# Mixture of experts: result rows weighted as they leave the second product and summed in memory by an adding scatter

**Profile.** One profiled execution on the slowest core, in us unless ns is written; L12 is line 12 of the kernel. 1 busy time (PEld: TensorE's weight loads), 2 busy tenths in 40 slices (PEclk: granted clock), 3 DMA queues, 4 the chain that ended last, 5 costly groups with the idle time before them and its releaser, 6 DMA issues. The chain is left out here.

```text
span 1295.5 us, 32530 instructions
## 1 busy us (share of the span) xinstructions
PE 1143.1 (88%) x11271; PEld 978.5 (76%) x11271; DVE 984.0 (76%) x1749; ACT 848.7 (66%) x1676; POOL 619.9 (48%) x865
## 2 busy tenths in 40 slices
PE   4599999999999999999872359999999999999865
PEld 4478788877776777776452259999999999999843
DVE  2458888888899888888744958888888887888545
ACT  2245565555566666665540169999999998999645
POOL 3004655556445545445434525544554555455258
PEclk9679999999999999999875579999999999999988
DMA  5777788778778877877200377766776677677175
GB/s 126 169 172 165 179 178 177 173 183 178 174 188 183 171 188 186 168 179 168 45 17 19 130 243 239 247 227 216 245 244 219 225 248 232 204 247 243 46 221 178
DMA packets 144389, 234.51 MB, mean 181 GB/s; under 512 B 21280, under 2 KB 114976, under 8 KB 138144
## 3 DMA queue, kind: packets, MB, share of 16 engines
q1 hardware_dynamic: 132512, 203.77, 59.6%
q0 software_dynamic: 10048, 28.85, 6.7%
q10 hardware_dynamic: 1728, 0.53, 0.2%
HBM read 175.98 MB, written 56.39 MB: 179 GB/s over the span
## 5 line engine op out<-in xcount | busy, mean ns | idle before, releaser
L430 ACT ACTIVATE probs<-t_bank 128x768 f32<-128x768 f32 (+1 forms) x256 | 235.2, 919 | 226.1 <-PE t_bank L719 122.5
L1408 DVE TENSOR_TENSOR wl<-w_raw,wh 128x512 fp32r<-128x512 f32 x312 | 215.4, 692 | 23.6 <-ACT wh L1374 2.7
L1374 ACT ACTIVATE wh<-w_raw 128x512 fp32r<-128x512 f32 x312 | 198.8, 639 | 6.6 <-PEq L968 6.6
L542 DVE TENSOR_REDUCE maxima<-s_bank 128x4 f32<-128x1024 f32 x128 | 156.0, 1219 | 42.2 <-PE s_bank L682 41.6
L1450 PE MATMUL h_bank<-xh,wh 128*128 128x256 f32 x624 | 180.5, 289 | 1.5 <-DVE xl L1412 1.5
L375 POOL TENSOR_TENSOR ot_lo<-ot,ot_hi 128x256 fp32r<-128x256 f32 x64 | 45.4, 728 | 279.2 <-ACT ot_hi L500 279.2
L1402 DVE TENSOR_TENSOR hl<-h,hh 128x256 fp32r<-128x256 f32 x312 | 133.0, 426 | 60.4 <-ACT h L1364 55.3
L1450 PE MATMUL h_bank<-xl,wh 128*128 128x256 f32 x624 | 177.2, 284 | 0.0
L1450 PE MATMUL h_bank<-xh,wl 128*128 128x256 f32 x624 | 176.7, 283 | 0.0
L1432 PE MATMUL y_bank<-wh,hl 128*128 128x256 f32 x624 | 176.0, 282 | 0.0
L1432 PE MATMUL y_bank<-wh,hh 128*128 128x256 f32 x624 | 175.5, 281 | 0.4 <-DVE hl L1402 0.4
(11 more groups left out here) (270 smaller groups left out, 2871.6 us busy)
## 6 DMA issues: line engine op xcount, KB each, us to landing
w_raw<-in_L_xattn_e_w_dram SPq DMA_DIRECT2D x78, 1024.0 KB, 5.4
q_stack<-qk_bounce SPq DMA_DIRECT2D x64, 256.0 KB, 4.5
k_stack<-qk_bounce SPq DMA_DIRECT2D x64, 256.0 KB, 7.5
qk_bounce<-q_hi SPq DMA_DIRECT2D x64, 128.0 KB
qk_bounce<-q_lo SPq DMA_DIRECT2D x64, 128.0 KB
qk_bounce<-k_hi SPq DMA_DIRECT2D x64, 128.0 KB
qk_bounce<-k_lo SPq DMA_DIRECT2D x64, 128.0 KB
q_stack<-qk_bounce SPq DMA_DIRECT2D x64, 128.0 KB, 4.8
```

The source lines that it names most:

```text
L430: a.activation(probs[g % 2][:, 2 * (p % 2):2 * (p % 2) + 2].rearrange("p h a s -> p h (a s)")[:, :, 0:cols], t_bank[:, :].rearrange("p (h ...
L542: v.tensor_reduce(maxima[s][:, :, half, :, i].rearrange("p q c -> p c q"), s_bank[:, :].rearrange("p (c q k) -> p c q k", c=2, q=ST), axis ...
L1374: a.activation(piece(wh[near.parity], j), piece(w_raw[near.parity], j), ACT.Copy).then_inc(act_w, 1)
L1408: v.tensor_tensor(piece(wl[near.parity], j), piece(w_raw[near.parity], j), piece(wh[near.parity], j).bitcast(F32), ALU.subtract).then_inc( ...
```

**Starting point.**

| what | us |
|---|---|
| median of 3 runs (1296.03 to 1303.0) | 1302.01 |
| the profiled execution, its span | 1297.35, 1295.5 |
| first and last write of `y_rows` (39 blocks) start | 775.8, 1224.8 |
| load of `x2_sb` issued, four pieces from | 748.4 |
| second gather for the first block issued (start), its rows used | 747.8, 756.0 |
| issue to landing of a gather of x2 rows, median | 3.0 |
| last scatter starts, first load of `combine` starts, its rows used | 1227.6, 1234.2, 1238.4 |
| aggregation of one row set in `combine` (128x2 from 128x6) | 0.165 |

**Task.**

```python
x = layernorm(x + attn(x, x, x, causal), g1, b1)
x = layernorm(x + attn(x, ctx, ctx), g2, b2)
# _moe, on the T = 4096 rows of x
router_weights = softmax(xf @ rw + rb)
topw, topi = top_k(router_weights, 2)
topw = softmax(topw)
combine = zeros((T, E)).at[arange(T)[:, None], topi].add(topw)
h = gelu(einsum('td,edf->etf', xf, w1) + b1[:, None, :])
eo = einsum('etf,efd->etd', h, w2) + b2[:, None, :]
x = layernorm(x + einsum('etd,te->td', eo, combine), g3, b3)
```

**Change tried.** The cross items store their rows a second time, in token order, to a tensor `total`. `route` also makes a table of the choice that each slot holds, and stores the weights as `by_choice`. In `experts` GpSimd gathers each slot's weight, VectorE multiplies each result row by it after the bias, and the scatter adds to `total` instead of writing to `by_token`; empty slots go to spare rows. `x2_sb` and `combine` are gone; `normalise_total` loads `total` in eight chunks of 512 KB, normalises and stores.

```diff
+                    if is_cross(norm):
+                        g.dma_start(total[S * (norm - B):S * (norm - B + 1)].rearrange("(t p) d -> p t d", p=P),
+                                    x_out[j][:, :, :]).then_inc(summed[j], 16)
...
# route
+            eng.wait_ge(weighed, 1)
+            eng.dma_start(by_choice.rearrange("(p n) w -> p (n w)", p=P), weight[:, :, :].rearrange("p n k -> p (n k)")).then_inc(weight_out, 16)
             eng.wait_ge(b1_stored, 16)
+            eng.wait_ge(weight_out, 16)
...
# experts, SyncE
-                if now.is_number(0):
-
-                    for q in range(4):
-                        eng.dma_start(x2_sb[:, q * NT // 4:(q + 1) * NT // 4, :].rearrange("p (b t) d -> p b t d", t=ST),
-                                      x2[q * B // 4:(q + 1) * B // 4].rearrange("b p t d -> p b t d")).then_inc(x2_back, 16)
...
# experts, GpSimd
-                far, was = c.block(2), c.block(-1)
+                far, now, was = c.block(2), c.block(0), c.block(-1)
+                if now.exists():
+
+                    wait(eng, ld_weight[now.parity], now.of_parity(16 * BT))
+                    g.tensor_copy(choice_now[now.parity][:, :], choice_of[:, bass.ds(now.number * BT, BT)]).then_inc(choice_copied, 1)
+                    wait(eng, dve_y, c.count(1, -2, 1))
+                    eng.wait_ge(choice_copied, c.count(1, 0, 1))
+
+                    g.tensor_tensor(carrier[:, :], choice_of[:, 0:1], choice_of[:, 1:2], ALU.add)
+                    for t in range(BT):
+                        g.indirect_dma_start(weight_now[now.parity][:, t:t + 1], None, by_choice,
+                                             bass.IndirectOffsetOnAxis(ap=choice_now[now.parity][:, t:t + 1], axis=0),
+                                             bounds_check=T * K - 1).then_inc(ld_weight[now.parity], 16)
                 if was.exists():
...
-                        g.indirect_dma_start(by_token, bass.IndirectOffsetOnAxis(ap=to_now[:, t:t + 1], axis=0),
-                                             y_rows[:, t, :], None, bounds_check=T * K + NBLK * BLK - 1).then_inc(y_stored, 16)
+                        g.indirect_dma_start(total, bass.IndirectOffsetOnAxis(ap=to_now[:, t:t + 1], axis=0),
+                                             y_rows[:, t, :], None, bounds_check=T + NBLK * BLK - 1,
+                                             compute_op=ALU.add).then_inc(y_stored, 16)
...
# experts, VectorE, after the bias
+                        last.then_inc(dve_biased, 1)
+                        eng.wait_ge(ld_weight[was.parity], was.of_parity(16 * BT, 16 * BT))
+                        eng.wait_ge(dve_biased, c.count(1, -1, 1))
+                        for t in range(BT):
+                            last = v.tensor_scalar(y_rows[:, t, :], y_rows[:, t, :], weight_now[was.parity][:, t:t + 1], None, ALU.mult)
                         last.then_inc(dve_y, 1)
...
# normalise_total in place of combine: R = 4, CH = 8, HR = 2
+            # SyncE
+            eng.dma_start(row[0][:, :, :], rows[0]).then_inc(landed[0], 16)
...
+            for c in range(1, CH):
+                eng.dma_start(row[c][:, :, :], rows[c]).then_inc(landed[c], 16)
+            for c in range(CH):
+                eng.wait_ge(biased, c + 1)
+                eng.wait_ge(biased_too, c + 1)
+                eng.dma_start(outs[c], o[c][:, :, :]).then_inc(stored, 16)
+            # GpSimd
+            for c in range(CH + 1):
+                if c < CH:
+                    eng.wait_ge(mean_d, c + 1)
+                    g.tensor_tensor(ve[c][:, :], mv[c][:, :, 1], eps[:, :], ALU.add).then_inc(ve_done, 1)
+                    g.tensor_tensor(minus[c][:, :], mv[c][:, :, 0], minus_one[:, :], ALU.mult)
+                    eng.wait_ge(ve_done, c + 1)
+                    g.tensor_tensor(rstd[c][:, :], ve[c][:, :], half[:, :], ALU.pow).then_inc(rs, 1)
+                    eng.wait_ge(rs, c + 1)
+                    g.tensor_tensor(shift[c][:, :], minus[c][:, :], rstd[c][:, :], ALU.mult).then_inc(shifted, 1)
+                if c >= 1:
+                    eng.wait_ge(gained, c)
+                    g.tensor_tensor(o[c - 1][:, 0:HR, :], o[c - 1][:, 0:HR, :], b_row[:, :].unsqueeze(1).to_broadcast(wide(HR)),
+                                    ALU.add).then_inc(biased, 1)
+            # ScalarE: o = row * rstd + shift, 4 x 128x256 a chunk, then normed
+            # VectorE
+            for c in range(CH + 1):
+                if c < CH:
+                    eng.wait_ge(landed[c], 16)
+                    for r in range(R):
+                        last = v.bn_stats(stats[c][:, r, :], row[c][:, r, :])
+                    last.then_inc(st_d, 1)
+                    eng.wait_ge(st_d, c + 1)
+                    for r in range(R):
+                        last = v.bn_aggr(mv[c][:, r, :], stats[c][:, r, :])
+                    last.then_inc(mean_d, 1)
+                if c >= 1:
+                    d = c - 1
+                    eng.wait_ge(normed, d + 1)
+                    v.tensor_tensor(o[d][:, :, :], o[d][:, :, :], g_row[:, :].unsqueeze(1).to_broadcast(wide(R)), ALU.mult).then_inc(gained, 1)
+                    eng.wait_ge(gained, d + 1)
+                    v.tensor_tensor(o[d][:, HR:R, :], o[d][:, HR:R, :], b_row[:, :].unsqueeze(1).to_broadcast(wide(R - HR)),
+                                    ALU.add).then_inc(biased_too, 1)
```

More of the change, by code:

```diff
@@ L80, in done_cross, with attention_program @@
     return min(max(it - B + 1, 0), B)
-def attention_program(nc, x, ctxt, sa, ca, ln1, ln2, router, tables, out):
+def attention_program(nc, x, ctxt, sa, ca, ln1, ln2, router, tables, out, total):
     stack = ExitStack()
@@ L180, in attention_program @@
         m_placed = [two(sem, f"m_placed{half}") for half in range(2)]
-        stored = two(sem, "stored")
+        stored, summed = two(sem, "stored"), two(sem, "summed")
         pe_xt, pe_ct, pe_q, pe_k, pe_v = sem("pe_xt"), sem("pe_ct"), sem("pe_q"), sem("pe_k"), sem("pe_v")
@@ L303, in _ @@
                 eng.wait_ge(stored[k], ITEMS // 2 * 16)
+                eng.wait_ge(summed[k], B // 2 * 16)
         @block.gpsimd
@@ L397, in _ @@
                     wait(eng, stored[j], 16 * (norm // 2))
+                    wait(eng, summed[j], 16 * max((norm - B) // 2, 0))
                     wait(eng, pe_x2t, done_cross(norm - 2))
@@ L921, in fill @@
         g.iota(self.choice[:, :, :], [[1, K], [K, NT]], base=1, channel_multiplier=0, allow_small_or_imprecise_dtypes=True)
-        g.iota(self.spare[:, :], [[P, NH]], base=T * K + 1, channel_multiplier=1, allow_small_or_imprecise_dtypes=True)
+        g.iota(self.spare[:, :], [[P, NH]], base=T, channel_multiplier=1, allow_small_or_imprecise_dtypes=True)
         g.iota(self.part[:, :], [[0, 1]], base=0, channel_multiplier=1, allow_small_or_imprecise_dtypes=True)
@@ L928, in fill, with moe_program @@
         g.tensor_copy(self.tri[:, :], self.tri_f[:, :])
-def moe_program(nc, x2, tables, b1, w1, w2, b2, g3, b3, out):
-    by_token = nc.dram_tensor("by_token", (T * K + NBLK * BLK, D), F32, kind="Internal").ap()
+def moe_program(nc, x2, total, tables, b1, w1, w2, b2, g3, b3, out):
+    by_choice = nc.dram_tensor("by_choice", (T * K, 1), F32, kind="Internal").ap()
     b1_cols = nc.dram_tensor("b1_cols", (P, E, FJ), F32, kind="Internal").ap()
@@ L939, in keep @@
             return outer.enter_context(nc.sbuf_tensor(name, shape, dt))
-        x2_sb = keep("x2_sb", [P, NT, D])
-        weight = [keep(f"weight{k}", [P, NT]) for k in range(K)]
         expert_of = keep("expert_of", [1, NBLK], I32)
@@ L944, in moe_program @@
         to_row = keep("to_row", [P, NH], I32)
+        choice_of = keep("choice_of", [P, NH], I32)
         w_raw = [keep(f"w_raw{k}", [P, WCOLS]) for k in range(2)]
@@ L947, in moe_program @@
         ld_w2 = [outer.enter_context(nc.semaphore(f"m_ldw2{k}")) for k in range(2)]
-        x2_back = outer.enter_context(nc.semaphore("x2_back"))
         def load_w1(eng, e, parity):
@@ L956, in load_w2, with route @@
                           w2[e].rearrange("(j p) d -> p j d", p=P)).then_inc(ld_w2[parity], 16)
[L958 to L964, removed]
+        route(nc, b1, tables, by_choice, expert_of, from_row, to_row, choice_of, b1_cols, load_w1, load_w2)
+        experts(nc, x2, total, w_raw, ld_w1, ld_w2, load_w1, load_w2, b2, expert_of, tables.ident,
+                from_row, to_row, choice_of, by_choice, b1_cols)
+        normalise_total(nc, total, g3, b3, out)
+def route(nc, b1, tables, by_choice, expert_of, from_row, to_row, choice_of, b1_cols, load_w1, load_w2):
     stack = ExitStack()
@@ L973, in sem @@
             return stack.enter_context(nc.semaphore(name))
+        weight = sb("weight", [P, NT, K])
+        gap = sb("gap", [P, NT])
         b1_rows = sb("b1_rows", [E * FJ, P])
@@ L1012, in route @@
         from_f = sb("from_f", [P, NH])
+        column_i = sb("column_i", [P, NH], I32)
+        where_f = sb("where_f", [P, NH])
         def bank(name):
```

(148 more changed lines are left out.)

**Effect.** The edit cost 2.1% of the run time.

The changed kernel takes 1328.12 us (four runs, 1321.88 to 1336.29) against 1301.95 before; the ratio is 1.0212, 95% interval 1.0174 to 1.025. The profiled execution took 1336.29 us, its span is 1334.5.

| stretch | before | after | difference |
|---|---|---|---|
| start to the first instruction of the expert stage | 745.07 | 754.02 | +8.9 |
| from there to the first write of `y_rows` | 30.7 | 27.4 | -3.3 |
| first to last write of `y_rows`, 38 steps | 449.0 (11.82 each) | 491.9 (12.95 each) | +42.9 |
| last write of `y_rows` to the first load of the end stage | 9.4 | 12.8 | +3.4 |
| from there to the end | 61.3 | 48.4 | -12.9 |

A forecast was written before the change was run, and what follows sets the result against it. The prediction took TensorE to bound the block loop at 11.8 us a block. From 1302 us it took 3 at the loop's start and 9 at the end, added 2 in the loop: 1292 us, range 1279 to 1330.

The forecast's parts named there:

- TensorE bounds the loop, and VectorE has room for two multiplications: Block loop: TensorE busy throughout at 11.8 us a block; VectorE rises from about 9.8 to about 10.8 us, still below.
- Two more gathers a block, about 3.5 us, fit barely in GpSimd's 4.3 us of waiting: Block loop: GpSimd's two more indirect transfers, about 1 us each, with gaps and index copy some 3.5 us; loop loses 2 us.
- The weight gather is the tight term: Block loop: GpSimd's added transfers and index copy, some 3.5 us a block, barely fit its 4.3 us wait for result rows.
- The way to the other side: Block loop: scatter lands or issues 1 to 1.5 us past its slack, 39 blocks wait, about 1340 us; slower given 0.29.
- 3 us at the loop's start: Loop's start: the 4 MB load of normalised rows goes; first gathered rows took seven microseconds against median 3.0, about 3 us back.
- 11 us at the end: End stage: 61 us paced by GpSimd becomes 50 us, VectorE pacing eight chunks of 4.6 us; 11 us saved.
- 2 us for a slower landing of the last scatter: Kernel's end: a slower landing of the adding scatter takes 2 us back from the 11 saved.
- Nothing in attention and routing: Attention and routing: one more store an item on a waiting GpSimd and an overlapping 32 KB store cost nothing.

**Why the prediction was wrong.**

It forecast 1292 us, faster than the 1302 before; the measured 1328.12 us lies inside its range of 1279 to 1330, on the other side.

**The main cause.** The addition in the scatter lengthens GpSimd's work: an issue of the scatter takes 1.64 us instead of 1.0 to 1.2, twice a block, and the index copy behind it takes longer too. GpSimd then has some 13 us of work a block, more than TensorE's 11.8, and the gather of x2 rows for a later block, which it issues behind the scatter, lands after TensorE wants to transpose those rows. TensorE waits 35.8 us in 400, 1.16 us a block; the loop goes from 11.82 to 12.95 us a block, 43 us in all. With the addition alone taken out of the scatter the kernel took 1283.3 us; with it out, and GpSimd filling a tile with a constant for 0.65 us after each scatter, about what the addition had cost it, 1327.2 us. So the addition costs by GpSimd's time, not by its traffic in memory.

Two limits lie close together here, and the addition lengthens both. One is the late gather: without the weight gather, where GpSimd waited 4.0 us a block for the result rows, the kernel took 1320.3 us with the rows gathered behind the adding scatter and 1279.9 with the same two operations in the other order. The other is the sum of GpSimd's work: in the changed kernel it came to the scatter about 1.6 us after the result rows were ready in 20 blocks of 30, and with result rows that were ready 0.6 us earlier (no multiplications) the loop still took 12.93 us. Which of the two holds the changed kernel itself no run separates.

Point by point:

- *TensorE bounds the loop, and VectorE has room for two multiplications.* Right of the kernel before and of VectorE: the multiplications take 0.35 us each, and without them the kernel took 1321.0 us, still 12.93 us a block.
- *Two more gathers a block, about 3.5 us, fit barely in GpSimd's 4.3 us of waiting; 0 to 4 us lost in the loop.* **This step failed, in three ways.** The weight gather measured 4.6 us. The scatter was priced as the plain one of the kernel before, though the change gives it an addition; and the 1 us for a transfer came from the last four scatters of the kernel, while in the loop a plain one averaged 1.18 us. And the waiting time was taken for the slack: GpSimd waited 4.3 us a block *ahead* of the scatter, for the result rows, while the work *behind* the scatter, the gather of rows, was due a fixed time after them. That distance grew by 2.24 us without the weight gather (6.69 to 8.93 us from the result rows to the second gather), and with it GpSimd works through 13 us a block with hardly a pause. The run with a plain scatter shows how little room was left: 7.47 us were in time, at 11.91 us a block, and GpSimd waited 0.6 us a block for the result rows.
- *The weight gather is the tight term.* Not on its own: without it the kernel took 1320.3 us, GpSimd had 4.0 us a block to spare, and TensorE still waited 30.5 us in 400.
- *The way to the other side: the scatter lands or issues 1 to 1.5 us late and each block waits, about 1340 us.* The size was right (1.13 us a block) and so was the operation. The wait was another: not the next result rows for the scatter's landing, but TensorE for the gather issued behind the scatter.
- *3 us at the loop's start from the load of x2 that goes.* Right in size: 30.7 to 27.4 us. The reading behind it was off: the gather awaited there started at 747.8 us and its rows were used at 756.0, 8.2 us and not 7, against a median of 3.0.
- *11 us at the end, paced by VectorE at 4.6 us a chunk.* About right in size, 61.3 to 48.4 us, 12.9, and in part by luck: VectorE's own work was 3.7 us a chunk (the gain on 1024 columns took 1.21 us and not 1.5), but the pace was 4.4, two chunks in 8.89 us, because VectorE waits for ScalarE's normalised rows, and ScalarE for GpSimd's shift.
- *2 us for a slower landing of the last scatter.* It was 3.4 us (9.4 to 12.8).
- *Nothing in attention and routing.* The profiled execution came to the experts 8.9 us later, but others with the same attention came at 743.0 to 750.3 us against 745.07 before; what the second store of the rows costs there is not settled.

The four terms that are settled, -3.3 + 42.9 + 3.4 - 12.9, make 30 us of the profiled difference; the medians differ by 26.

The Trainium skill (DMA: Bandwidth & Descriptors, "SWDGE vs HWDGE vs iDMA") ties accumulation in a DMA to GpSimd's queue, where software writes the descriptors. In this trace the adding scatter indeed takes GpSimd's own time, 1.64 us for 128 rows. The Trainium skill (the same page, "Anatomy of one DMA") says of descriptor generation "You can emit a lot of descriptors before the incremental cost shows up". Here 128 rows already cost their issuer 1.0 to 1.2 us, and the addition, which came with 96 more packets, about 0.6 more than the plain scatter in the otherwise equal kernel. That was enough for the whole loss, so for this kernel the measurement decides; how much of an issue goes by the number of descriptors no run separates.

Not tried: the changed kernel whole, with its weight gather and the row gather ahead of the scatter. GpSimd's 13 us a block might hold it then; no run shows it, and it would tell the two limits apart.

**What to carry to other kernels.**

Before work is added to an engine that waits, look at what stands behind that wait in its program and when that is needed: slack ahead of a scatter is not slack for the gather behind it. Add up that engine's own work for a block as well; the two limits can lie close together. An indirect transfer is priced first by what its issue takes on GpSimd, the addition included; an order that puts the transfer with the earliest deadline first can be worth more than the saved transfer (1320.3 against 1279.9 us here). When an operation may cost both on its issuer and in memory, take it away and give the issuer's time back with something local: that told the two apart here.

**What the runs showed of the hardware.**

- The addition makes an indirect scatter of 128 rows of 1 KB longer to issue on GpSimd (1.64 against 1.02 us with the plain one in the otherwise equal kernel), and the index copy behind it longer too, 0.97 against 0.54 us.
- It cuts the same bytes into more packets: GpSimd's queue moved 33.09 MB in 21312 packets with it and in 13824 without, 96 more for each of 78 scatters.
- GpSimd's additions of 128x256 slowed VectorE's work in the loop: a multiplication took 463 ns on average instead of 351, and the two-input low part of the activations 663 instead of 425. A fill of 128x640 by GpSimd did not: 351 and 427.
- Without the weight gather TensorE felt the late rows only in about every second block (16 waits in 31 blocks), and that still cost the mean: 2 us each, 1 us a block.
